# Gated linear attention: the order of one step's instructions on TensorE, VectorE, ScalarE and GpSimd

### What is the reference?

```python
qkv_raw = einsum('bsh,ch->bcs', x, W_qkv);  z = einsum('bsh,vh->bsv', x, W_z)
qkv = silu(causal_conv(qkv_raw, conv_w))        # 4 taps for each channel
q, k, v = heads(qkv);  q, k = l2norm(q) * scale, l2norm(k)
g, beta = -exp(A_log) * softplus(a + dt_bias), sigmoid(b)
def step(state, q_t, k_t, v_t, g_t, beta_t):
    state = state * exp(g_t)
    delta = (v_t - state @ k_t) * beta_t
    state = state + outer(delta, k_t)
    return state, state @ q_t
out = (norm_w * rmsnorm(y) * silu(z)) @ W_out.T
```

### What does the change do?

Four lists of calls are reordered, on GpSimd, ScalarE, VectorE and TensorE in that order in the diff. No call is added, removed or altered; front and drain are as before.

```diff
--- before.py
+++ after.py
@@ -1126,17 +1126,17 @@
                 later, ahead, now, solving, output = heads_at(n)
                 output(gain_pow)
                 ahead(seeds)
+                now(minus_i)
                 ahead(square, 0)
-                now(minus_i)
                 ahead(square, 1)
                 output(scale_rows)
                 ahead(rnorm, 0)
                 later(kqv_low)
+                ahead(rnorm, 1)
                 output(wo_low)
                 output(y_low)
                 ahead(m16)
                 now(z_low)
-                ahead(rnorm, 1)
 
             def drain():
                 before, last = N - 2, N - 1
@@ -1285,33 +1285,33 @@
                     now(keep_v, 0)
                     now(keep_v, 1)
                 now(keep_x, 1)
+                output(wo_high)
+                ahead(scale_out, V0)
                 ahead(silu, K)
                 now(keep_t, 1)
-                ahead(scale_out, V0)
                 ahead(silu, Q)
-                later(kqv_high)
                 ahead(scale_out, V1)
+                now(keep_x, 2)
                 solving(round_v)
-                now(keep_x, 2)
                 now(keep_t, 2)
                 ahead(norm_of, 0)
-                ahead(norm_of, 1)
+                ahead(silu, V0)
                 solving(keep_first, 1)
-                ahead(silu, V0)
+                later(kqv_high)
                 now(keep_x, 3)
                 solving(gate, 0)
+                ahead(norm_of, 1)
                 now(keep_t, 3)
-                output(wo_high)
                 solving(gate, 1)
-                now(z_high)
+                now(keep_x, 4)
                 now(keep_t, 4)
-                now(keep_x, 4)
                 solving(keep_o, 0)
                 output(y_high)
+                now(keep_t, 5)
                 now(keep_x, 5)
+                now(z_high)
+                solving(keep_o, 1)
                 ahead(silu, V1)
-                solving(keep_o, 1)
-                now(keep_t, 5)
                 ahead(keep_v, 0)
                 now(keep_whole, 6)
                 ahead(keep_v, 1)
@@ -1483,8 +1483,8 @@
 
             def step(n):
                 later, ahead, now, solving, output = heads_at(n)
+                now(first_t)
                 now(mask, 0)
-                now(first_t)
                 output(gain_input)
                 now(mask, 1)
                 ahead(conv, K, 1)
@@ -1496,25 +1496,25 @@
                 output(gain_of)
                 ahead(conv, Q, 3)
                 solving(solved, 0)
+                now(mask, 2)
                 ahead(conv, V0, 1)
-                now(mask, 2)
+                solving(carried)
                 ahead(conv, V0, 2)
-                solving(carried)
                 now(q_factor)
                 ahead(conv, V0, 3)
                 ahead(conv, V1, 1)
                 now(mask, 3)
                 ahead(conv, V1, 2)
+                ahead(scan, 0)
                 ahead(conv, V1, 3)
-                ahead(scan, 0)
                 solving(residual, 1)
                 now(mask, 4)
+                ahead(unit_k)
                 ahead(scan, 1)
-                ahead(unit_k)
                 solving(solved, 1)
+                ahead(scan, 2)
                 output(gated, 0)
                 output(gated, 1)
-                ahead(scan, 2)
                 now(mask, 5)
                 ahead(scan, 3)
                 ahead(matrices, 0)
@@ -1754,27 +1754,27 @@
                 now(level_left, 1)
                 solving(first, 0)
                 ahead(project, Q)
+                solving(residual, 0)
                 now(level_right, 1)
-                solving(residual, 0)
                 if n == 0:
                     now(turn_v, 0)
                     now(turn_v, 1)
                 ahead(project, V0)
                 solving(correction, 0)
+                now(level_left, 2)
                 ahead(project, V1)
-                now(level_left, 2)
                 solving(carried)
+                now(level_right, 2)
                 ahead(sums, 0)
-                now(level_right, 2)
+                now(level_left, 3)
                 ahead(sums, 1)
                 solving(first, 1)
-                now(level_left, 3)
                 solving(gate, 0)
                 now(level_right, 3)
                 solving(residual, 1)
                 now(level_left, 4)
+                ahead(rk_cast)
                 solving(gate, 1)
-                ahead(rk_cast)
                 solving(correction, 1)
                 output(y_turn, 0)
                 now(level_right, 4)
```

### What does the profiler show before the change?

The page is one execution under the profiler, slowest core; times in us unless marked ns, Lnnn a source line. Parts: engine busy times, 40 slices in busy tenths (PEclk is TensorE's granted clock), DMA queues, the critical chain, the costliest instruction groups (busy, mean ns, idle before and its releaser), DMA issues. The chain is left out here.

```text
span 776.3 us, 16038 instructions; the slowest of 8 cores (770.7 to 776.3 us)
## 1 busy us (share of the span) xinstructions
PE 690.5 (89%) x6185; PEld 594.7 (77%) x6185; DVE 586.6 (76%) x1094; ACT 437.9 (56%) x991; POOL 372.2 (48%) x364
## 2 busy tenths in 40 slices
PE   5995958779899999999999999999999987649995
PEld 4763747568788888888888888888888877648885
DVE  1684356789898898988989889898998963455554
ACT  1352534357767676765767766666676656324441
POOL 2341615335446565564645646457465453335440
PEclk9998986779999999999999999999999999958998
DMA  8700001422304314043140431405222000740000
GB/s 249 235 2 2 1 0 32 68 28 44 83 10 73 45 40 82 14 71 41 44 84 12 73 51 33 84 1 84 22 63 55 16 15 14 115 63 0 2 1 28
DMA packets 22987, 38.36 MB, mean 49 GB/s; under 512 B 4800, under 2 KB 11008, under 8 KB 22144
## 3 DMA queue, kind: packets, MB, share of 16 engines
q1 hardware_dynamic: 22912, 37.34, 24.4%
HBM read 36.74 MB, written 0.59 MB: 48 GB/s over the span
## 5 line engine op out<-in xcount | busy, mean ns | idle before, releaser
L1347 DVE SCALAR_TENSOR_TENSOR conv_out<-delta_banks,taps_head,conv_out 128x510 f32<-128x510 f32 (+2 forms) x192 | 139.5, 739 | 6.7 <-ACT conv_out L1164 4.7
L1430 DVE TENSOR_TENSOR y<-delta_banks,c_level 128x512 f16<-128x512 f32 x112 | 77.3, 690 | 27.5 <-PE delta_banks L1660 25.4
L1079 POOL TENSOR_TENSOR y_cols_low<-XT,y_cols_high 128x1024 fp32r<-128x1024 f32 x14 | 33.2, 2370 | 80.1 <-ACT y_cols_high L1188 80.1
L1374 DVE TENSOR_TENSOR delta_matrices<-delta_banks,decay 128x768 f32<-128x768 f32 x64 | 58.2, 952 | 16.5 <-PE delta_banks L1609 15.2
L1253 ACT ACTIVATE x<-delta_banks 128x512 f16<-128x512 f32 x80 | 47.6, 595 | 28.8 <-PE delta_banks L1678 28.7
L1567 PE MATMUL delta_banks<-XT_high,w_kqv_high 128*128 128x512 f32 x128 | 56.9, 445 | 5.8 <-PEq L504 3.1
L1164 ACT ACTIVATE conv_out<-delta_banks,taps_head 128x512 f32<-128x512 f32 x64 | 43.8, 685 | 29.4 <-PE delta_banks L1567 29.3
L1677 PEld LDWEIGHTS delta_banks<-y,t 128*128 128x128 f16 x640 | 44.7, 103 | 16.3 <-issue 9.5
L1359 DVE TENSOR_TENSOR_SCAN decay<-decays_spread,decay_seeds 128x256 f32<-128x256 f32 x60 | 56.1, 936 | 0.0
L1677 PE MATMUL delta_banks<-y,t 128*128 128x64 f16 x640 | 51.9, 198 | 3.5 <-DVE y L1430 3.1
L1258 ACT ACTIVATE t<-delta_banks 128x512 f16<-128x512 f32 x80 | 48.1, 602 | 11.1 <-PE delta_banks L1678 11.1
(11 more groups left out here) (225 smaller groups left out, 2236.4 us busy)
## 6 DMA issues: line engine op xcount, KB each, us to landing
w_kqv_head<-in_w_in SPq DMA_DIRECT2D x16, 512.0 KB, 11.3
decays_spread<-decay_scratch SPq DMA_DIRECT2D x15, 512.0 KB, 10.1
w_z_head<-in_w_in SPq DMA_DIRECT2D x16, 256.0 KB, 5.9
w_out_head<-in_w_out SPq DMA_DIRECT2D x16, 256.0 KB, 10.4
up_words<-in_pg SPq DMA_DIRECT2D x1, 1024.0 KB, 9.5
up_words<-in_pu SPq DMA_DIRECT2D x1, 1024.0 KB, 12.0
up_words<-in_pd SPq DMA_DIRECT2D x1, 1024.0 KB, 15.1
delta_matrices<-in_sg SPq DMA_DIRECT2D x8, 128.0 KB, 6.0
```

Of the source, the lines that this page charges most:

```text
L1347: v.scalar_tensor_tensor(acc[:, :, lag:256], raw[:, :, 0:256 - lag], cw[:, m % 2, ct, 3 - lag:4 - lag], acc[:, :, lag:256], ALU.mult, ALU. ...
L1374: v.tensor_tensor(MP2[:, m % 3, 2 * b:2 * b + 2, part, :], bank[:, keys_bank(m, b, part), 0:384].unsqueeze(1).to_broadcast([P, 2, 384]), D ...
L1430: v.tensor_tensor(Y16[:, lv, :, :].rearrange("p g (b two s) -> p g b two s", two=2, s=1 << lv)[:, :, :, 0, :], bank[:, YB, :].rearrange("p ...
```

### How fast was the old version?

| what | value |
|---|---|
| time, median of 3 (range) | 778.14 us (777.93 to 785.49) |
| profiled execution: its own time / span of the slowest core | 777.99 / 776.3 us |
| busy over the span: PE, DVE, ACT, POOL | 89%, 76%, 56%, 48% |
| busy from 300 to 400 us: PE, DVE, ACT, POOL | 97.49, 90.44, 67.75, 58.98 us |
| granted TensorE clock in that stretch | 0.98 |
| busy from 600 to 650 us (the last steps): PE, DVE | 44.62, 36.74 us |

### Faster or slower?

Slower: a run takes 1.6% more time than it did.

| what | before | after |
|---|---|---|
| time, median of 6 each | 778.99 us | 791.18 us |
| ratio (95% interval) | | 1.0163 (1.0126 to 1.0200) |
| profiled execution: its own time | 777.99 us | 799.27 us |
| span of core 6 in the profiled execution | 776.3 us | 789.8 us |
| steps on core 6 from the fourth on, granted clock 1.00 | 32.06 to 32.12 us | 33.33 to 33.35 us |

The changed kernel is 1.6% slower. Its profiled execution is about 8 us longer than its other ones, because core 0 came to the linear attention 7.2 us after core 6, ahead of anything that was changed. Core 6 of both kernels is therefore compared. In some executions one die of four cores, or one core, runs at a lower clock; the medians in the table count them, while the ratios leave them out, and so do the times and differences under "The experiments", where the changed kernel counts as 791.17 - 778.14 = 13.0 us slower.

The account below looks back on a forecast made before the run. TensorE, nearly full, was taken to bound the gain at about 12 us over 15 steps; 0.4 us gained less 0.2 lost gives 0.2 us a step, 3 us in all, from 778.1 to 775 us, range 766 to 786.

Parts of the forecast that it names:

- TensorE nearly full, but waiting for VectorE: Linear attention step of about 32.1 us: TensorE busy 97.49 of 100 us, its largest gap, 0.67 us, waiting for VectorE.
- `first_t` ahead of mask 0 gives nothing by itself: VectorE's list: taking first_t earlier fills a pause, but the second mask still waits for the same TensorE product; no gain.
- The first scan and GpSimd's subtraction block each other: VectorE's first scan lasts 1.54 us, the second 0.75, while GpSimd subtracts the rounded weights; taken as mutual blocking.
- In the new order that subtraction starts later and the scan earlier, which may spare up to 0.8 us of a step: VectorE's first scan against GpSimd's weight subtraction: up to 0.8 us of a step gained, half counted, 0.4 us.
- A pause of about 0.2 us at the carried rows: VectorE reaches the carried rows at about 410.22, their TensorE product ends at 410.33: about 0.2 us lost a step.
- The strongest way to the other side: Later weight subtraction and second GpSimd power meet scan 1 and q factors: 0.6 us more a step, 787 us; slower 0.22.
- 15 steps times the step's loss: Linear attention: the change per step was multiplied by 15 full steps, 0.2 us a step giving 3 us.
- best case: Scan freed and nothing blocked in its place: TensorE's gap closes and the time is 768 us; faster by over 1% 0.27.

### Why was the prediction wrong?

The forecast was 775 us (766 to 786) and "within 1%" as the likeliest case; the time was 791.18 us, 1.6% slower. The main cause is one moved call: ScalarE's rounding of the projection weights stands later in its list, so GpSimd's subtraction of 2.4 us that waits for it starts just when VectorE is in the middle of scan 0 (the first of the four scans by which it forms a head's decays, of two instructions each), and holds the scan's second instruction for 2.1 us. With that one call put back, and every other one in the new order, the kernel took 780.28 us beside 779.40 us for the kernel before, a ratio of 0.9997 (0.9968 to 1.0026).

- **TensorE nearly full, but waiting for VectorE, whose work from the second mask to the solved rows has no pause and does not change: right.** A step at full clock grew from 32.07 to 33.34 us, which is 1.27 us. From the start of scan 0 to what follows it VectorE needs 1.78 us before (1.54 and 0.39, overlapping) and 3.03 us after (0.68 and 2.50): 1.25 us more. TensorE's own largest wait in the new kernel, 1.68 us for a convolution behind the scan, is for the most part a shadow: with that convolution put ahead of the scan the wait was gone, and the kernel still took 787.87 us.
- **`first_t` ahead of mask 0 gives nothing by itself: right.** VectorE reaches the second mask early and waits 0.74 us for its product; the mask starts 2.17 us into the step, where it started at 2.18. No run made this move alone, but with it in place and the weight rounding put back, the time is that of before.
- **The first scan and GpSimd's subtraction block each other: right, and decisive.** This step was read from one scan of 1.54 us beside its twin of 0.75. The subtraction cut into four pieces brought the held instruction from 2.50 to 0.88 us and the time to 782.5 and 782.8 us. The Trainium skill states the rule ("SBUF — State Buffer", section "SBUF: two separate sides"): VectorE instructions with two SBUF inputs and GpSimd instructions that read SBUF share a pair of ports, and "whichever [...] starts first gets the pair for the whole instruction; the other fully blocks". For the two subtractions of weights the traces agree: 2.50 us for an instruction of 0.39, ending 0.27 us behind the other engine's, while a convolution with an operand in PSUM kept its 0.74 us inside a subtraction. For GpSimd's power on 128x4 elements they do not, though it reads SBUF and lasts 1.0 us: a scan instruction that started in the middle of it took its usual 0.67 us.
- **"In the new order that subtraction starts later and the scan earlier, which may spare up to 0.8 us of a step": this is the step that failed.** The term was counted as 0.4 us gained, and measured 1.25 us lost. The direction was right: the subtraction started 15.20 us into the step for 14.08 before, the scan 14.85 for 15.45. What was missing is where that puts them. The scan is two instructions, 0.68 and 0.39 us long, and the subtraction lasts 2.4 us; released 0.35 us after the scan's start, it let the first through and stopped the second until its own end. Before, it had already run for 1.37 us when the scan came up, and so held it for 0.86 us only. With the rounding moved in the old order alone, the subtraction started 0.26 us ahead of the scan, which was worse still: 801.33 us.
- **A pause of about 0.2 us at the carried rows (VectorE is ready for them before their product on TensorE ends): right in kind.** It measured 0.34 us. It was made up by something not foreseen: the gain product took 0.15 us in place of 0.55, since GpSimd's square had moved away from it. These two nearly cancel.
- **The strongest way to the other side, 787 us at 0.22: near.** It had the mechanism, the later subtraction meeting VectorE's chain, but named scan 1 and the q factors as what it meets; it was scan 0's second half, for 1.25 us a step and not 0.6. With the subtraction cut into pieces scan 1 was held too, for 1.05 us, by the output weights' subtraction and not by the second power.
- **15 steps times the step's loss: too simple.** It would be 19 us. From the first head's level products to the sixteenth's the loss was 11.9 us, because the granted clock of TensorE falls for some microseconds in some steps. A step of before then takes 33.3 to 33.5 us; in the changed kernel those slower products fall into TensorE's new idle time, and the step stays at 33.3. Of the last 12 full steps 8 were at full clock before, 8 x 1.25 = 10.0 us more after; the 4 others became 0.6 us shorter together, and the whole stretch, 390.59 us before and 399.98 us after, lost 9.4. The three steps ahead of them lost the other 2.5.

What stays open: whether taking away all holds would bring the 768 us that the prediction named as its best case. No kernel without any hold was run.

### What carries over to other kernels?

When VectorE is the chain and GpSimd works beside it, an order of calls is also an order of holds: a VectorE instruction with both inputs in SBUF can pay whatever is left of the GpSimd instruction that it meets. Here the subtractions of whole weight tiles held the scans and the power on a few elements did not, so look in the trace for which ones do. Ask of every call that releases GpSimd work when that work will start, and put it where VectorE works on PSUM for as long as it lasts, or cut it in pieces (here 782.6 us in place of 791.2). In a profile, look for one instruction whose duration differs from that of its twins, by form, before looking at waits: a hold is booked as busy time, and the waits on other engines are its shadow.

### What did the runs show of the hardware?

- A hold is not in the idle columns at all: the held scan instruction is "busy" for 2.50 us, and VectorE's busy time per step rises from 29.24 to 30.27 us with the same work.
- The hold goes both ways and by single instructions. GpSimd's subtraction took 2.48 us where it started during the scan and 2.37 elsewhere, another one 1.65 for 1.28; between two GpSimd instructions that are both ready, a waiting VectorE instruction gets its turn.
- A held scan instruction ends a fixed time behind the GpSimd instruction that held it, which tells the holder from its neighbours: 128x128 ones 0.27 us behind (459.16 and 458.89 us in the changed kernel, 425.05 and 424.78 with the pieces), 128x256 ones 0.55 us behind (425.42 and 424.87 with the convolution put back).
- Not every GpSimd instruction holds. The power on 128x4 elements lasts 1.0 us, and in the six kernels' traces, all cores together, 279 scan instructions start while one runs; none lasted over 0.03 us longer than its twins.
- The granted clock of TensorE sank to 0.50, its level of 1.2 GHz, for a few microseconds in some steps (from 477.43 to 480.84 us before), and a gate product took 0.63 us there for its usual 0.40. Ahead of that fall TensorE was busy for 9.96 of 10 us, but in the same part of the step before it was so for 9.95 and the clock stayed, so no run here shows what makes it fall. The mean over such a step is 0.95. It costs 1.2 to 1.5 us of a step that TensorE fills and nothing of one that VectorE sets.
